# A macaron layer with gated delta attention: three dense PSUM banks, taps by DMA, gates from Exp and Ln

## The chip, the cores and the metric

One Trainium2 chip, all 8 cores. The batch has 8 sequences and each core computes one of them alone, with its own copy of the weights. The metric is device time in microseconds of the slowest core; every execution is one launch. Engines are named as in the profile: PE (TensorE matmul), PEld (its weight loads), DVE (VectorE), ACT (ScalarE), POOL (GpSimd), SP (SyncE, here the issuer of DMAs).

## The reference, cut to what matters

x is 8 x 8192 x 1024; FFN, projections and Wproj are 1024 x 1024, K and V together 1024 x 512.

```
x = x + 0.5 * ffn(layernorm(x))       # ffn: x @ (W + up_aux @ lora_up @ lora_down @ down_aux).T + b
x = x + attn(layernorm(x))
x = x + 0.5 * ffn(layernorm(x))

# attn, H = 16 query heads, HKV = 4 key/value heads, D = 64, K = 4 taps:
q = short_conv(x @ Wq.T, cwq);  k = short_conv(x @ Wk.T, cwk);  v = short_conv(x @ Wv.T, cwv)
beta = sigmoid(x @ Wbeta.T + b_beta);  g = silu(x @ Wgate.T)
gk = -exp(A_log) * softplus(x @ Wgk.T + dt_bias)
q, k = l2norm(q), l2norm(k)
def step(S, inp):                      # over the 8192 tokens, S is 64 x 64 for each head
    qt, kt, vt, bt, gt = inp
    S = S * exp(gt)
    S = S + bt * (kt[:, None] * (vt - kt @ S)[None, :])
    return S, (qt @ S) * D ** (-0.5)
o = o * rsqrt(mean(o * o, axis=-1) + 1e-05) * rms_w
y = (o * g) @ Wproj.T
```

## The kernel before, in words

The 8192 tokens of a core are cut into 64 tiles of 128 tokens (two chunks of 64). All weights lie in SBUF as bf16; W and its low-rank update are added at the start, scaled by 0.5, into `wf`. Six x buffers `xr` of 128 x 1024 f32 hold the residual stream and are loaded and stored by SP.

The work is a software pipeline written out by hand. Loop period p works on five tiles at once: n1 = p+1 (LN1, first FFN, LN2), a = p (projections K/V, Q, gate; the convolutions), q = p-1 (the P stage: decay matrices and the inverse of the 64 x 64 triangular system in levels 0 to 5), s = p-2 (the recurrence over the two chunks, the output norm, the gating), w = p-3 (Wproj, LN3, second FFN, store). Each engine has its own program with the steps of a period in a fixed order, and each step waits on semaphores; nothing is reordered, so a step that waits holds all that is queued behind it on its engine.

**PE and its banks.** Fourteen "dense" groups a period write whole 512-column PSUM banks: `kv, q0, wp0, ckv, wp1, q1, cq0, f10, f11, cq1, g0, f20, g1, f21`. kv, q0, q1, g0, g1 are projections of LN2's output (`feature_major`, L301: 32 matmuls with 128 columns); wp is Wproj, f1 and f2 the FFNs (`token_major`, L293: 8 matmuls with 512 columns); ckv, cq0, cq1 are the short convolutions (`conv`, L310). The groups take turns on two banks `D`: `open_group` waits until the bank's former content has been read (`s_dfree`). The convolution multiplies a diagonal 128 x 128 matrix per tap with a shifted window of `raw`, four taps to a block of 128 channels. Another bank, `TR`, takes the transposes of the LN outputs (L317), those of K and V (L323) and the 8-column product for beta and decay (L457). PE's smaller steps: `p_first` (L333 to L350: K K^T, sums of decays, sums of squares of k and q), `p_e0` (L358), `p_level` (L369 to L384), `p_wk` (L394), `p_kq` (L404), `s_first` (L413 to L421) and `s_second` (L429, L435) for each chunk, sums of squares of o (L521), and the spread of the output norm's factor `cc` over 64 partitions (L555).

**The order on PE late in the period** is: f10, level 5, f11, wk, LN3's transposes, cq1, spread of cc, g0, kq, f20, g1, LN2's transposes, f21; `p_first` of the tile stands at the head of the next period.

**DVE** adds the FFN and Wproj results to xr (`residual`, L620), takes the statistics (bn_stats, L614), does z = product + bias (L687), the gate product (L625), the level sums (L630), U, the states, attn (L658), og (L732), and copies LN2's transposes out (L747). LN1's statistics stand at the head of its period, the f21 residual at the end.

**ACT** normalizes (L760; waits for rstd), copies out LN1's and LN3's transposes (L765), the projections into `raw` (L770), the convolutions (L777), `EE` of each level, K and V transposes (`kvt`, L831), `nWk` (L865). The silu gate is one Tanh per half (L783) and on DVE (th + 1) * D. Dx, ssq, eGx, dec, EGb (L806 to L815) are read from `p_first`'s result; thb, za, ey (L825 to L828) begin beta and the softplus.

**POOL** does rstd of each LN (L890 to L894, with a power), the decay mask products (Dm, bm, DbS, L909 to L913), `ik`, St, Vk, eGK, Kd, the state decay, the softplus as a polynomial of four columns with a drain behind each instruction (L932 to L952), the decay products gkf, gkh, gkl, Rh, Rl, `qt` (L977), `cc` as a power of 16 columns (L986), the FFN bias (`add_bias`, L899), the squares k2 and q2 (L991, L1003) and the three-column halo of `raw`.

**SP** stores a tile once its f21 residual is added, and then loads a new tile into that buffer.

## Time and profile before

| | |
|---|---|
| median of 3 runs | 2958.97 us (2958.63 to 3018.08) |
| profiled execution, span of the slowest core | 2964.2 us |
| spans of the eight cores | 2949.5 to 2964.2 us, granted clock 0.897 to 0.907 |
| DMA | 85.44 MB, mean 29 GB/s; queue of SP 6.7% of 16 engines |

The profiled execution's time is its span; it lies 5 us above the median. The engine totals are averages over all stages; what a step is worth is read from the period in which it stands, from the time at which it starts, and from what ended the idle time before it. The bracket behind a row of the timeline is the idle time of the engine before that instruction and its releaser. PEclk is the granted clock as a share of 2.4 GHz; its two levels here are 1.0 and 0.5.

### The profile page before, as it was taken

Reading aid. Unit: us, or ns where it says so; the run is one execution under the profiler, and the core shown is the slowest. Engines: PE = TensorE matmul, PEld = TensorE weight load, DVE = VectorE, ACT = ScalarE, POOL = GpSimd, SP = SyncE. Lnnn points to the kernel's source line nnn. Section 1 sums busy time; section 2 is a strip of 40 time slices with the busy share of each in tenths; the row PEclk is TensorE's granted clock in tenths of the full one; section 3 lists DMA queues with packets and bytes.
Section 4 is the critical chain, followed back from the end, with each engine's and each line's share of the span. In section 5 each row is a group of like instructions: output and inputs, shape, how many; then the busy total and the mean of one; then the engine's idle time right before and its main releaser. Section 6 shows DMA issues by size and latency. Waiting matters only on the chain.

```text
span 2964.2 us, 89496 instructions; the slowest of 8 cores (2949.5 to 2964.2 us)
## 1 busy us (share of the span) xinstructions
PE 2315.0 (78%) x33244; PEld 1686.5 (57%) x33556; DVE 1306.8 (44%) x2955; ACT 1079.8 (36%) x1986; POOL 1819.5 (61%) x3340
## 2 busy tenths in 40 slices
PE   1578787887887888788888878878878878878876
PEld 0455565665665555556655556656656556656553
DVE  2244444444444444444444444444444444444434
ACT  0233343343333333343343333333333334333331
POOL 0466666666666666666666665666665666666673
PEclk9889999898898898998899898888889899888998
DMA  9100000000000000000000000000000000000000
GB/s 177 37 2 26 21 30 29 17 30 30 16 31 30 16 31 30 16 30 30 16 30 30 16 30 30 19 28 30 20 27 31 20 27 30 23 23 30 23 9 29
DMA packets 27302, 85.44 MB, mean 29 GB/s; under 512 B 5098, under 2 KB 6122, under 8 KB 26880
## 3 DMA queue, kind: packets, MB, share of 16 engines
q1 hardware_dynamic: 21312, 72.04, 6.7%
q0 software_dynamic: 5568, 7.67, 1.8%
...
q14 instruction: 144, 1.18, 0.1%
...
## 4 chain that ended last, share of the span: by engine, by line
PE 27%; POOLq 21%; issue 20%; POOL 18%; DVE 6%; DVEq 4%; DMA 2%; ACT 2%; ACTq 0%; SPq 0%
PE D L301 9%; PE D L293 8%; POOL xr L899 5%; POOL qt L977 4%; PE D L310 3%; DVE xr L620 3%; POOLq L943 3%; POOLq L893 3%; POOLq L945 3%; PE TR L317 2%; POOLq L935 2%; DMA xr<-ffn_WT 2%; POOLq L891 2%; PE O L555 2%; POOLq L933 2%
## 5 line engine op out<-in xcount | busy, mean ns | idle before, releaser
L620 DVE TENSOR_TENSOR xr<-xr,D 128x512 f32<-128x512 f32 x384 | 263.6, 687 | 745.1 <-POOL xr L899 470.8
L293 PE MATMUL D<-wf,hT 128*128 128x512 bf16 x1861 | 523.3, 424 | 26.2 <-issue 20.0
L890 POOL TENSOR_SCALAR rs<-mv 128x1 f32<-128x1 f32 x192 | 43.8, 228 | 771.1 <-DVE mv L614 766.0
L760 ACT ACTIVATE hb<-xr,rs 128x1024 bf16<-128x1024 f32 x192 | 238.2, 1240 | 406.1 <-POOL rs L894 400.1
L293 PEld LDWEIGHTS D<-wf,hT 128*128 128x128 bf16 x2048 | 197.8, 105 | 249.6 <-issue 95.4
L899 POOL TENSOR_TENSOR xr<-xr,biasb 128x1024 f32<-128x1024 f32 x128 | 300.7, 2349 | 3.2 <-ACT hb L760 3.1
L301 PE MATMUL D<-hT,wq 128*128 128x128 bf16 x4096 | 298.6, 240 | 0.0
L765 ACT ACTIVATE hT<-TR 128x1024 bf16<-128x1024 bf16 x128 | 131.1, 1024 | 432.9 <-PE TR L317 428.5
L301 PEld LDWEIGHTS D<-hT,wq 128*128 128x128 bf16 x4096 | 283.1, 110 | 0.2
L301 PE MATMUL D<-hT,wg 128*128 128x128 bf16 x4096 | 280.3, 233 | 0.0
L301 PEld LDWEIGHTS D<-hT,wg 128*128 128x128 bf16 x4096 | 264.4, 106 | 24.6 <-issue 9.2
L310 PE MATMUL D<-raw,dg 128*128 128x128 bf16 x3072 | 241.4, 240 | 5.4 <-DVE xr L620 5.4
L293 PE MATMUL D<-wp,og 128*128 128x512 bf16 x899 | 226.3, 394 | 23.0 <-issue 23.0
L384 PE MATMUL PP<-St,EE 64*64 64x64 bf16 x2560 | 98.2, 197 | 165.7 <-ACT EE L790 164.9
L794 ACT ACTIVATE EE<-PP 128x512 bf16<-128x512 f32 x256 | 152.9, 597 | 193.3 <-PE PP L373 164.0
L310 PEld LDWEIGHTS D<-raw,dg 128*128 128x128 bf16 x3072 | 212.6, 108 | 8.5 <-issue 5.9
L986 POOL TENSOR_TENSOR cc<-vv,half 128x16 bf16<-128x16 f32 x64 | 186.7, 2916 | 0.4 <-DVE vv L714 0.2
L384 PEld LDWEIGHTS PP<-St,EE 64*64 64x64 bf16 x2560 | 70.9, 113 | 194.7 <-issue 194.6
L625 DVE SCALAR_TENSOR_TENSOR gate<-th,D 128x512 bf16<-128x512 f32 x128 | 88.0, 687 | 210.2 <-ACT th L783 210.0
L783 ACT ACTIVATE th<-D 128x512 f32<-128x512 f32 x128 | 76.4, 597 | 281.0 <-PE D L301 281.0
L770 ACT ACTIVATE raw<-D 128x512 bf16<-128x512 f32 x192 | 113.4, 590 | 142.7 <-PE D L301 142.7
L323 PE MATMUL TR<-ident_s,kvc 128*128 128x128 bf16 x256 | 31.2, 260 | 168.7 <-DVE z L687 168.7
...
## 6 DMA issues: line engine op xcount, KB each, us to landing
xr<-x SPq DMA_DIRECT2D x64, 512.0 KB, 3.5
out<-xr SPq DMA_DIRECT2D x64, 512.0 KB, 2.7
xr<-ffn_WT SPq DMA_DIRECT2D x8, 512.0 KB, 8.5
...
biasb<-ffn_b SPq DMA_DIRECT2D x1, 512.0 KB, 6.2
```

The lines of the kernel that those rows point to most:

```text
L293: i = e.matmul(out=D[b][:, :], lhsT=act_T[:, cb, :], rhs=w[:, cb * C + nh * 512: cb * C + (nh + 1) * 512], start=(cb == 0), stop=(cb == 7))
L301: i = e.matmul(out=D[b][:, blk * 128:(blk + 1) * 128], lhsT=w[:, cb * width + (first + blk) * 128: cb * width + (first + blk + 1) * 128], ...
L310: i = e.matmul(out=D[b][:, blk * 128:(blk + 1) * 128], lhsT=dg[:, ((first + blk) * 4 + j) * 128: ((first + blk) * 4 + j + 1) * 128], rhs=r ...
L384: i = e.matmul(out=PA[cr, h * 64:(h + 1) * 64], lhsT=ee[cr, 1, h, :], rhs=St[(k - 1) % 2][cr, h, :], start=True, stop=True)
L620: e.tensor_tensor(out=half, in0=half, in1=D[b][:, :], op=Alu.add).then_inc(s_dfree[b], 1)
L760: e.activation(out=hb[k][:, :], in_=xr[n % XB][:, :], func=Act.Identity, scale=rs[k][:, 1:2], bias=rs[k][:, 2:3]).then_inc(s_hb[k], 1)
L765: e.activation(out=hT[k][:, :, :], in_=TRb[:, :], func=Act.Copy).then_inc(s_hT[k], 1)
L770: e.activation(out=raw[n % 2][:, first:first + 4, 3:131], in_=D[b][:, :], func=Act.Copy)
L794: e.activation(out=EE[k % 2][:, :, :, :], in_=PB[:, :], func=Act.Copy).then_inc(s_EE, 1)
L899: e.tensor_tensor(out=xr[n % XB][:, :], in0=xr[n % XB][:, :], in1=biasb[:, :], op=Alu.add).then_inc(s_xb[k], 1)
L977: i = e.tensor_tensor(out=qt[q % 2][:, p2 * 4:(p2 + 1) * 4, :], in0=qc[q % 2][:, p2 * 4:(p2 + 1) * 4, :], in1=EGb[:, p2, :].unsqueeze(1).b ...
L986: e.tensor_tensor(out=cc[:, :], in0=vv[:, :], in1=half16[:, :], op=Alu.pow).then_inc(s_c, 1)
```

## The change

- The transposes of LN1, LN2 and LN3 become dense groups (`t1`, `t2`, `t3`): 17 turns a period, on three banks D instead of two; the bank `TR` is gone. DVE copies all three out (`rows_of`).
- The convolution reads `tapA` and `tapB`, in which 64 channels and the same channels shifted by one token lie on 128 partitions. SP fills them from `raw` with four DMAs for each of kv, q0 and q1. A matmul then does two taps for 64 channels, into one half of the partitions. V comes out with tokens on the partitions and is not transposed; K still is (`k_transposes`, `kt`).
- The gate's sigmoid is exp(-ln(1 + exp(-x))) on ACT: Relu (a clamp), Exp, Ln, Exp in place, with drains. Softplus and beta use Exp and Ln on ACT and two DVE instructions; the polynomial on POOL is gone. One table set is loaded by hand at the start.
- The sums of squares of q and o go into one [128, 128] block (`s_sums`), cc becomes Ln and Exp on it, and `s_spread` distributes it with 8 matmuls.
- Order: `p_first` of tile a stands between LN2's transposes and f21, in a's own period, with Dx, ssq and one EG (in place of eGx, dec, EGb) on ACT between nWk and the sigmoid of g1; LN1's statistics and rstd are made a period earlier; the second f21 residual is added in the next period; add_bias of LN1 stands ahead of the decay products, squaring q ahead of LN3's rstd.
- At the start, the diagonal weights are built by one DVE instruction instead of 48.

```diff
-        PERIODS = range(-1, NT + 3)
-        DENSE = [("kv", 0), ("q0", 0), ("wp0", -3), ("ckv", 0), ("wp1", -3), ("q1", 0), ("cq0", 0), ("f10", 1),
-                 ("f11", 1), ("cq1", 0), ("g0", 0), ("f20", -3), ("g1", 0), ("f21", -3)]
+        PERIODS = range(-2, NT + 4)
+        DENSE = [("kv", 0), ("q0", 0), ("wp0", -3), ("t1", 1), ("wp1", -3), ("ckv", 0), ("q1", 0), ("cq0", 0),
+                 ("f10", 1), ("f11", 1), ("cq1", 0), ("t3", -3), ("g0", 0), ("f20", -3), ("g1", 0), ("t2", 1), ("f21", -3)]
...
-            def conv(kind, n, first):
+            def conv_channels(b, blks, first):
+                for blk in blks:
+                    for pair in range(2):
+                        for half, tap in enumerate((tapA, tapB)):
+                            i = e.matmul(out=D[b][half * 64:(half + 1) * 64, blk * 128:(blk + 1) * 128],
+                                         lhsT=dg[:, 4 * (first + blk) + 2 * half + pair, :],
+                                         rhs=tap[:, first + blk, 2 * pair:2 * pair + 128],
+                                         start=(pair == 0), stop=(pair == 1))
+                return i
+
+            def conv_q(kind, n, first):
                 b = open_group(kind, n)
-                for blk in range(4):
-                    for j in range(4):
-                        i = e.matmul(out=D[b][:, blk * 128:(blk + 1) * 128],
-                                     lhsT=dg[:, ((first + blk) * 4 + j) * 128: ((first + blk) * 4 + j + 1) * 128],
-                                     rhs=raw[n % 2][:, first + blk, j:j + 128], start=(j == 0), stop=(j == 3))
+                conv_channels(b, range(4), first).then_inc(s_dfull[b], 1)
+
+            def conv_kv(n):
+                b = open_group("ckv", n)
+                conv_channels(b, range(2), 8)
+                for blk in range(2):
+                    for half, tap in enumerate((tapA, tapB)):
+                        for pair in range(2):
+                            h = 2 * blk + half
+                            i = e.matmul(out=D[b][:, 256 + h * 64:256 + (h + 1) * 64],
+                                         lhsT=tap[:, 10 + blk, 2 * pair:2 * pair + 128],
+                                         rhs=dg[:, 4 * (10 + blk) + 2 * half + pair, :],
+                                         start=(pair == 0), stop=(pair == 1))
...
             def transposes(k, n):
+                b = open_group("t" + k, n)
                 for cb in range(8):
-                    i = e.matmul(out=TRb[:, cb * 128:(cb + 1) * 128], lhsT=hb[k][:, cb * 128:(cb + 1) * 128],
+                    i = e.matmul(out=Db[b][:, cb * 128:(cb + 1) * 128], lhsT=hb[k][:, cb * 128:(cb + 1) * 128],
                                  rhs=ident[:, :], start=True, stop=True, is_transpose=True)
...
+
+            def k_transposes(n):
+                for blk in range(2):
+                    i = e.matmul(out=SBb[:, 768 + blk * 128:768 + (blk + 1) * 128],
+                                 lhsT=kvc[n % 2][:, blk * 128:(blk + 1) * 128],
...
+            def s_sums(s):
+                for k, src in enumerate((q2, o2)):
+                    for b in range(2):
+                        for g in range(4):
+                            i = e.matmul(out=SB[32 * g:32 * (g + 1), 384:512], lhsT=gath[:, 32 * b:32 * (b + 1)],
+                                         rhs=src[:, 2 * g + b, :], start=(k == 0 and b == 0), stop=(k == 1 and b == 1))
+                i.then_inc(s_ss, 1)
...
+            def s_spread(s):
+                for b in range(4):
+                    for half in range(2):
+                        hr = slice(half * 64, (half + 1) * 64)
+                        i = e.matmul(out=O[half][:, b * 128:(b + 1) * 128], lhsT=spread[hr, b * 128:(b + 1) * 128],
+                                     rhs=cc[hr, :], start=True, stop=True)
+                i.then_inc(s_cb, 1)
...
-                if live(q):
-                    e.wait_ge(s_R, upto(q))
-                    e.wait_ge(s_q2, upto(q))
-                    e.wait_ge(s_k2, upto(q))
-                    e.wait_ge(s_attn, 2 * upto(q - 1))
-                    p_first(q)
...
+                if live(n1):
+                    e.wait_ge(s_hb["1"], upto(n1))
+                    transposes("1", n1)
...
+                if live(a):
+                    e.wait_ge(s_tap["q1"], 64 * (a + 1))
+                    conv_q("cq1", a, 4)
+                if live(w):
+                    e.wait_ge(s_hb["3"], upto(w))
+                    transposes("3", w)
+                if live(s):
+                    e.wait_ge(s_S32, 2 * (s + 1))
+                    e.wait_ge(s_v, s)
+                    e.wait_ge(s_q2, upto(s))
+                    e.wait_ge(s_o2, 2 * s + 2)
+                    s_sums(s)
+                if live(a):
+                    if a == 0:
+                        e.wait_ge(ldg, 16)
+                    feature_major("g0", a, wg, C, 0)
...
+                    s_spread(s)
                 if live(w):
                     e.wait_ge(s_hT["3"], upto(w))
                     token_major("f20", w, hT["3"], wf, 0)
+                if live(q):
+                    e.wait_ge(s_nWk, upto(q))
+                    e.wait_ge(s_qc, 2 * (q + 1))
+                    p_kq(q)
                 if live(a):
                     feature_major("g1", a, wg, C, 4)
                     e.wait_ge(s_hb["2"], upto(n1))
                     transposes("2", n1)
+                if live(a):
+                    e.wait_ge(s_attn, 2 * upto(q))
+                    e.wait_ge(s_k2, upto(a))
+                    e.wait_ge(s_R, upto(a))
+                    p_first(a)
...
+                e.tensor_tensor(out=gate[n % 2][:, nh * 4:(nh + 1) * 4, :], in0=sg[nh][:, :], in1=D[b][:, :],
+                                op=Alu.mult).then_inc(s_dfree[b], 1)
+
+            def rows_of(k, n):
+                b = bank_of("t" + k, n)
+                e.wait_ge(s_dfull[b], nth("t" + k, n) + 1)
+                e.tensor_copy(out=hT[k][:, :, :], in_=Db[b][:, :]).then_inc(s_hT[k], 1)
+                e.drain().then_inc(s_dfree[b], 1)
...
-                if live(s):
-                    u_of(s, 0)
+                if live(w - 1):
+                    residual("f21", w - 1, 1)
+                    e.drain().then_inc(s_x3, 1)
...
+                    rows_of("3", w)
+                if live(a):
+                    gate_half("g0", a, 0)
+                if live(s):
+                    e.wait_ge(s_cb, upto(s))
                     for half in range(2):
...
                 if live(q):
+                    attn_of(q, 0)
                     attn_of(q, 1)
+                if live(n1):
+                    rows_of("2", n1)
                 if live(a):
                     gate_half("g1", a, 1)
...
+            def sigmoid_of(kind, n, nh):
                 b = bank_of(kind, n)
+                if n >= 1:
+                    e.wait_ge(s_dfree[bank_of(kind, n - 1)], nth(kind, n - 1) + 1)
                 e.wait_ge(s_dfull[b], nth(kind, n) + 1)
-                e.activation(out=th[nh][:, :], in_=D[b][:, :], func=Act.Tanh, scale=0.5).then_inc(s_th, 1)
+                e.activation(out=sg[nh][:, :], in_=D[b][:, :], func=Act.Relu, bias=cst[:, 4:5])
+                e.drain()
+                e.activation(out=sg[nh][:, :], in_=sg[nh][:, :], func=Act.Exp, scale=-1.0, bias=cst[:, 4:5])
+                e.drain()
+                e.activation(out=sg[nh][:, :], in_=sg[nh][:, :], func=Act.Ln, bias=cst[:, 3:4])
+                e.drain()
+                e.activation(out=sg[nh][:, :], in_=sg[nh][:, :], func=Act.Exp, scale=-1.0).then_inc(s_sg, 1)
...
+                    e.activation(out=ze[:, :], in_=za[:, :], func=Act.Exp, scale=-1.0)
+                    e.drain()
+                    e.activation(out=zl[:, :], in_=ze[:, :], func=Act.Ln, bias=cst[:, 3:4]).then_inc(s_zl, 1)
...
+                    e.wait_ge(s_q2, upto(s))
+                    conv_of("cq0", a, qc[a % 2][:, 0:4, :], s_qc)
+                    e.wait_ge(s_kvtr, upto(a))
+                    e.wait_ge(s_KV, upto(q))
+                    e.activation(out=kt[:, :], in_=SBb[:, 768:1024], func=Act.Copy).then_inc(s_kt, 1)
...
+                if live(s):
+                    e.wait_ge(s_ss, upto(s))
+                    e.activation(out=lnv[:, :], in_=SB[:, 384:512], func=Act.Ln, bias=cst[:, 0:1]).then_inc(s_v, 1)
+                    e.drain()
+                    e.wait_ge(s_cb, upto(s - 1))
+                    e.activation(out=cc[:, :], in_=lnv[:, :], func=Act.Exp, scale=-0.5).then_inc(s_c, 1)
+                if live(a):
+                    sigmoid_of("g0", a, 0)
+                if live(n1):
+                    normalize("2", n1)
                 if live(q):
                     e.wait_ge(s_wk, upto(q))
                     e.activation(out=nWk[q % 2][:, :, :, :].rearrange("m p c i -> m c p i"), in_=PPr[:, :, 0:128],
                                  func=Act.Copy, scale=-1.0).then_inc(s_nWk, 1)
+                    e.wait_ge(s_pa, upto(a))
+                    e.wait_ge(s_DbS, upto(a - 1))
+                    e.activation(out=Dx[:, :, :], in_=PA[:, 128:384], func=Act.Exp).then_inc(s_Dx, 1)
+                    e.wait_ge(s_pb, upto(a))
...
+                    e.activation(out=ssq[:, :], in_=PB[:, 392:396], func=Act.Identity, bias=cst[:, 0:1])
+                    e.activation(out=EG[a % 2][:, :], in_=PB[:, 128:392], func=Act.Exp).then_inc(s_pact, 1)
+                    sigmoid_of("g1", a, 1)
...
-                    e.tensor_scalar(out=d, in0=ey[:, :], scalar1=2.0, scalar2=None, op0=Alu.add)
-                    e.drain()
-                    e.tensor_tensor(out=r, in0=d, in1=cst[:, 3:7], op=Alu.pow)
...
-                    e.tensor_scalar(out=pl, in0=pl, scalar1=2.0, scalar2=None, op0=Alu.mult)
-                    e.drain()
+                if live(n1):
+                    add_bias("1", n1)
+                if live(a):
+                    e.wait_ge(s_zs, upto(a))
                     e.wait_ge(s_pb, upto(a - 1))
-                    e.tensor_tensor(out=gkf[:, :], in0=pl, in1=bgrow[:, 8:12], op=Alu.mult)
+                    e.tensor_tensor(out=gkf[:, :], in0=zs[:, 0:4], in1=bgrow[:, 8:12], op=Alu.mult)
...
+                    e.wait_ge(s_ss, upto(s - 1))
+                    e.tensor_tensor(out=q2[:, :, :], in0=qc[s % 2][:, :, :], in1=qc[s % 2][:, :, :],
+                                    op=Alu.mult).then_inc(s_q2, 1)
+                if live(w):
+                    rstd("3", w)
+                if live(q):
+                    e.wait_ge(s_kt, upto(q))
+                    e.tensor_tensor(out=eGK[:, :], in0=kt[:, :], in1=rp(EG[q % 2][:, 256:260]), op=Alu.mult)
+                    e.tensor_tensor(out=Kd[q % 2][:, :], in0=kt[:, :], in1=rp(EG[q % 2][:, 260:264]), op=Alu.mult)
+                    e.tensor_tensor(out=Vk[q % 2][:, :], in0=kvc[q % 2][:, 256:512], in1=rp(ik[:, :]),
+                                    op=Alu.mult).then_inc(s_KV, 1)
...
-                    e.tensor_tensor(out=cc[:, :], in0=vv[:, :], in1=half16[:, :], op=Alu.pow).then_inc(s_c, 1)
-                if live(n1):
-                    add_bias("1", n1)
...
+            def taps(kind, n):
+                first = FIRST[kind] * HALO
+                size = 4 * HALO
+                src = raw[n % 2][:, :, :].rearrange("q b t -> q (b t)")
+                e.wait_ge(s_raw[kind], n + 1)
+                for half, tap in enumerate((tapA, tapB)):
+                    hr = slice(half * 64, (half + 1) * 64)
+                    dst = tap[:, :, :].rearrange("q b t -> q (b t)")
+                    e.dma_start(out=dst[0:64, first:first + size],
+                                in_=src[hr, first:first + size]).then_inc(s_tap[kind], 16)
+                    e.dma_start(out=dst[64:128, first:first + size - 1],
+                                in_=src[hr, first + 1:first + size]).then_inc(s_tap[kind], 16)
```

## Rows read from the trace of the kernel before

**Rows 1.** The page's first part: busy us, share of the span and instructions.

```profile
PE 2315.0 (78%) x33244; PEld 1686.5 (57%) x33556; DVE 1306.8 (44%) x2955; ACT 1079.8 (36%) x1986; POOL 1819.5 (61%) x3340
```

**Rows 2.** The page's chain that ended last, by engine (a q is its sequencer).

```profile
PE 27%; POOLq 21%; issue 20%; POOL 18%; DVE 6%; DVEq 4%; DMA 2%; ACT 2%; ACTq 0%; SPq 0%
```

**Rows 3.** The kvt copy's instructions, one per tile: count, durations, first and last start.

```profile
L831 ACT ACTIVATE kvt<-TR x64: 578/597/599, 137.1 to 2899.3; 128x512 bf16<-128x512 bf16 x64
```

**Rows 4.** The chain in order of time, 1500 to 1600 us: start, us, what.

```profile
1511.72 2.35 POOL xr L899
...
1532.32 0.68 POOL DbS L913
...
1554.17 2.35 POOL xr L899
```

**Rows 5.** PE's timeline, two turns around 1550 us: start, us, instructions.

```profile
1518.07 0.64 PE L555 MATMUL O<-ident_s,cc 128*64 128x128 bf16 x16
1518.63 1.96 PE L301 MATMUL D<-hT,wg 128*128 128x128 bf16 x32
1520.53 0.41 PE L404 MATMUL PP<-qc,kvc 64*64 64x256 bf16 x8
...
1526.66 0.25 PE L333 MATMUL PP<-kvc 64*64 64x64 bf16 x8
...
1527.95 0.31 PE L413 MATMUL SB<-Vk,TT 64*64 64x64 bf16 x4
...
1533.84 0.38 PE L323 MATMUL TR<-ident_s,kvc 128*128 128x128 bf16 x4 [2.64 <-DVE z L687]
1534.06 2.65 PE L301 MATMUL D<-hT,wq 128*128 128x128 bf16 x32
...
1578.03 1.95 PE L301 MATMUL D<-hT,wq 128*128 128x128 bf16 x32
...
1582.26 0.29 PE L413 MATMUL SB<-Vk,TT 64*64 64x64 bf16 x4
...
1582.94 1.07 PE L310 MATMUL D<-raw,dg 128*128 128x128 bf16 x16
1583.94 0.22 PE L369 MATMUL PP<-EE 64*64 64x64 bf16 x2
...
1592.09 1.67 PE L293 MATMUL D<-wf,hT 128*128 128x512 bf16 x7 [0.16 <-issue]
```

**Rows 6.** Windows of 2 us: stretch, PE busy, granted clock, DMA share, GB/s.

```profile
1536.00:1538.00 2.00, 1.67 (x17) 0.50 0.00 0
```

**Rows 7.** Groups by line and shape: busy us, mean ns of one, idle before.

```profile
L760 ACT ACTIVATE hb<-xr,rs 128x1024 bf16<-128x1024 f32 x192 | 238.2, 1240 | 406.1 <-POOL rs L894 400.1 <-issue 6.0
...
L625 DVE SCALAR_TENSOR_TENSOR gate<-th,D 128x512 bf16<-128x512 f32 x128 | 88.0, 687 | 210.2 <-ACT th L783 210.0
...
L783 ACT ACTIVATE th<-D 128x512 f32<-128x512 f32 x128 | 76.4, 597 | 281.0 <-PE D L301 281.0
...
L555 PEld LDWEIGHTS O<-ident_s,cc 128*64 128x64 bf16 x1024 | 50.9, 163 | 12.9 <-issue 12.6
...
L865 ACT ACTIVATE nWk<-PP 128x256 bf16<-128x256 f32 x64 | 24.2, 378 | 17.3 <-PE PP L394 17.3
```

**Rows 8.** ACT's timeline: the drain between za and ey, and EGb.

```profile
1533.90 0.19 ACT L826 ACTIVATE za<-z 128x4 f32<-128x4 f32 x1
1534.16 0.20 ACT L828 ACTIVATE ey<-za 128x4 f32<-128x4 f32 x1
...
1572.60 0.40 ACT L815 ACTIVATE EGb<-PP 128x256 bf16<-128x256 f32 x1
```

**Rows 9.** The page's DMA issues: count, KB each, median us from issue to landing.

```profile
xr<-x SPq DMA_DIRECT2D x64, 512.0 KB, 3.5
out<-xr SPq DMA_DIRECT2D x64, 512.0 KB, 2.7
```

**Rows 10.** SP's timeline: one issue of a store.

```profile
1440.65 0.34 SPq L1024 DMA_DIRECT2D out<-xr  x1
```

More of the change, by code:

```diff
@@ L49, in host_constants @@
     m["sel2"] = sel.astype(bf)
+    gather = np.zeros((128, 2, 32), np.float32)
+    for e in range(2):
+        for r in range(2):
+            gather[r * 64:(r + 1) * 64, e, 2 * e + r] = 1.0
+    m["gath"] = gather.reshape(128, 64).astype(bf)
+    spread = np.zeros((128, 4, 128), np.float32)
+    for half in range(2):
+        for b in range(4):
+            for r in range(2):
+                spread[64 * half + 32 * (b // 2) + 2 * (b % 2) + r, b, r * 64:(r + 1) * 64] = 1.0
+    m["spread"] = spread.reshape(128, 512).astype(bf)
     cst = np.zeros((128, 8), np.float32)
@@ L170, in build_program @@
         q2 = sb("q2", [128, 8, 128], BF16)
-        ssq = sb("ssq", [128, 20], F32)
-        eGx = sb("eGx", [128, 8], F32)
-        dec = [sb(f"dec{i}", [128, 2, 2], F32) for i in range(2)]
+        ssq = sb("ssq", [128, 4], F32)
+        EG = [sb(f"EG{i}", [128, 264], F32) for i in range(2)]
         rk2 = sb("rk2", [128, 4], F32)
@@ L176, in build_program @@
         ik = sb("ik", [128, 4], F32)
-        sqq = [sb(f"sqq{i}", [128, 16], F32) for i in range(2)]
         Dx = sb("Dx", [128, 4, 64], BF16)
@@ L181, in build_program @@
         DbS = sb("DbS", [128, 4, 64], F32)
-        EGb = sb("EGb", [128, 2, 128], BF16)
-        kvt = sb("kvt", [128, 512], BF16)
         Vk = [sb(f"Vk{i}", [128, 256], BF16) for i in range(2)]
@@ L767, in raw_of @@
-            def raw_of(kind, n, first):
+            def raw_of(kind, n):
                 b = bank_of(kind, n)
                 e.wait_ge(s_dfull[b], nth(kind, n) + 1)
-                e.activation(out=raw[n % 2][:, first:first + 4, 3:131], in_=D[b][:, :], func=Act.Copy)
+                e.activation(out=raw[n % 2][:, FIRST[kind]:FIRST[kind] + 4, 3:131], in_=D[b][:, :],
+                             func=Act.Copy).then_inc(s_raw[kind], 1)
                 e.drain().then_inc(s_dfree[b], 1)
-                e.drain().then_inc(s_raw, 1)
```

560 lines of the change are left out of this document (249 added, 311 removed).

## The prediction

> **What bounds the kernel now.** I read four views, in this order. The busy totals [rows 1] show that no engine is full: PE has work in 78% of the span, POOL in 61%, DVE in 44%, ACT in 36%. The chain that ended last [rows 2] then says that the time is not one engine's: PE holds 27% of it, POOL and its sequencer together 39%. The first and the last kvt copy, one per tile and 64 in all, give the turn [rows 3]: (2899.3 - 137.1) / 63 = 43.84 us, and 2964.2 - 2762.2 = 202 us lie outside these 63 turns. Followed through one turn, the chain is a ring that closes on add_bias of LN1 on POOL, at 1511.72 and again at 1554.17 [rows 4]: add_bias, residuals and statistics on DVE, a stretch of PE, then rstd, the decay mask, the softplus polynomial, the query scaling, rstd, the power for cc and again add_bias, nearly all of it on POOL. PE only follows: it stands 2.64 us for z [rows 5], and after that wait its clock was granted at half level [rows 6]. So two things decide what the change is worth: whether the POOL ring is cut, and which ring is the longest after it.
>
> **What leaves the ring.** The polynomial (some twenty POOL instructions with a drain behind each) becomes one Ln on ACT and two DVE instructions of four columns; cc becomes Ln and Exp on ACT; add_bias stands ahead of the decay products instead of behind them; statistics and rstd of LN1 are made a period earlier; squaring q moves ahead of rstd of LN3. POOL loses the polynomial and cc and gains nothing, so I let POOL no longer set the turn, and check that below. What takes its place I find by walking the new order, with PE at full clock, from the first matmul of kv to the first of the next kv.
>
> **Stretch A, kv to the end of g0 (PE dense).** From the start of q0 to that of f10, before's PE ran almost without a wait: 1578.03 to 1592.09, 14.06 us, and f10 itself takes some 1.75 (seven recorded matmuls 1.67) [rows 5]: 15.8 in all. The same groups stand there in the new order, and the sums of squares in it have 16 matmuls before and after. To it come: kv 1.9 and g0 1.9 (a group of 32: 1518.63 to 1520.53 [rows 5]); the first chunk's halves of the recurrence 0.68 (1582.26 to 1582.94) and half of the 1.0 between the conv and the next dense group, 0.5; f11 1.75; the last level and the key transposes, some 0.25; t3 0.45; cq1. A conv group takes 1.00 now (1582.94 to 1583.94). After it, its 16 matmuls have a stationary operand of 64 columns and alternate between the halves of the array. The nearest row is the broadcast of cc, which has just that shape (128*64, 128 columns, 16 of them, alternating): 1518.07 to 1518.63, 0.56 us [rows 5]. Bounds are 0.56 and 1.00; I take 0.57, since the form is the same. That is -0.85 for two groups in the stretch and +0.57 for cq1. Sum: 15.8 + 3.8 + 1.18 + 1.75 + 0.25 + 0.45 + 0.57 - 0.85 = 22.95. Two waits remain: e0 needs EE, which comes after bb, two products on POOL (0.68 for DbS [rows 4], as much for bm) and one on DVE, 2.5 behind the gate product that also releases kv, while kv lasts 1.9: 0.6 late. And g0's bank waits 0.15 for the residual of f11. A = 23.7.
>
> Column tiling and weights: the Trainium skill, "TensorEngine Tiling (Array Packing)", Restrictions and Gotchas, says that column tiling excludes fast weight loading. The trace's weight loads of that shape are indeed longer, 163 ns [rows 7], though 16 of them passed in 0.56 us; by the rule alone the time would be the third rival's below.
>
> **Stretch B, end of g0 to the next kv.** Call the end of g0 zero. The gate was one Tanh of 597 ns [rows 7]; it becomes Relu, Exp, Ln, Exp with drains. Three passes carry a bias by pointer: normalize has two pointers and takes 1240 ns for 1024 columns, where EGb and Tanh (256 columns 0.40, 512 columns 0.60) extrapolate to 1.0, so one costs some 0.1 [rows 7, 8]. A drain costs 0.07: za ends at 1534.09 and ey starts at 1534.16 [rows 8]. A ladder is 3 x 0.69 + 0.60 + 3 x 0.07 = 2.88. Bounds: 2.4 (four bare passes, no drain) and 4.0 (1.0 each); I take 2.9. ACT runs in order: ladder of g0 0.15 to 3.05, normalize of LN2 to 4.2, nWk (0.38 [rows 7]) to 4.5. PE has done wk, the spread and f20 by 2.2 and waits there for nWk until 4.7: **a new wait of 2.5 us**, and g1, t2, the start of the next tile's P stage and f21 are queued behind it. Then kq 0.35, g1 1.9, t2 0.45: 7.4. p_first waits for attn on DVE, which has done the gate product (0.69 [rows 7]), og, the f20 residual and, behind kq, the four attn products by about then: 7.45. p_first took 1.29 (1526.66 to 1527.95 [rows 5]), less 0.3 for the q sums that leave it: 8.45. f21 ends at 10.2. ACT does Dx, ssq and EG behind p_first, and EG (0.40 [rows 8]) ends at 9.3; only then comes the ladder of g1, to 12.1, then the gate product on DVE, to 12.9. The next kv needs g1's bank (turns 14 and 17 of three banks), so it starts at 13.1: **a second new wait of 2.7 us** on PE, with everything queued behind it. Three banks don't help here, as the bank is held by the ladder. B = 13.1.
>
> Off the path by this walk: the two LN copies that DVE takes over (they run while PE does other groups, with 0.5 us or more to spare; without that cover 0.7 each); cc's two ACT passes (done 1 us ahead of g0's end); the taps. Each conv now reads copies of raw that SP makes with four DMAs. An issue takes 0.34 [rows 10], so the fourth leaves 1.4 after raw; a landing lies between nothing beyond that and the 2.7 of an output store or 3.5 of an input load, both eight times larger [rows 9]. I take 2.0, nearest to the store. conv comes 5 to 9 us after raw, so 3.4 is hidden; with 3.5 the margin of cq1 is nil. The taps wait behind the output store on SP, which itself waits for the f21 residual; that is done before raw of q0.
>
> **The sum.** At full clock a turn is 23.7 + 13.1 = 36.8 us. Clock: the wait of 2.64 us before q0 left that group at 2.65 us in one turn and 1.95 in the next [rows 5], and the two us behind at half level [rows 6]: 1.4 lost, or nothing. I put 0.7 on each of two new waits of that length, bounds 0 and 1.4 each: 38.2. Outside the 63 turns I take 190 of the 202 us: the diagonal weights are built by one instruction instead of 48, and the two first periods lose the same links. 63 x 38.2 + 190 = 2597; the profiled execution's span lies 5 above the median of the runs shown, so **2590**.
>
> **The rivals.**
> - Warm clock and short ladders. With no half level after the waits and ladders of 2.5 the turn is 36.0: 2453. For it: half of the waits of this length cost nothing. Against: two a turn. 0.12.
> - Dearer ladders. If a pass with its drain is 1.0, each ladder is 1.1 longer, both lie on the ring: 40.4, 2730. For it: no row shows four dependent passes over 512 columns. 0.12.
> - Column halves that don't overlap. At 16 x 0.163 = 2.6 a conv, three times 2.0 more: 44.3, 2976, within 2% of now. Against it is the row of the same shape. 0.03.
> - POOL keeps the ring, so the change does not do what it says. From bb, POOL has mask products, ik, St, add_bias, the decay, Sdec, q2, rstd of LN3 and three products before KV, some 17 us; kt on ACT waits for KV, and the second half of the recurrence on PE waits for kt, with 0.3 to spare in my walk. POOL 3 us later gives 41.2, 2780. 0.08.
> - Slower than before: the tap DMAs run one behind the other. Twelve a turn, with store and load, are 12d + 6.2; at d = 3.5 that is 48.2 a turn, 3222. It takes over from d = 2.67 (38.2) and is slower than now from 3.13. Against it: the 16 engines are nearly idle now, and a store of eight times the size lands in 2.7. 0.04.
>
> **How the numbers follow.** The forecast case (2500 to 2690) has 0.61. The range takes in the first two rivals, 2440 to 2750, and leaves out 0.15. Some 2% is what a measurement here can tell from no change: faster by more than that 0.93, within it 0.03, slower 0.04.
>
> **What would show it.** Right: kvt's successor (kt) every 38 us; PE standing some 2.5 us ahead of kq, released by nWk, and some 2.7 ahead of kv, released by the gate product; a conv group at 0.6; POOL below 60% and out of the chain. Wrong: PE waiting at a conv for a DMA, at the second half of the recurrence for kt, or a granted clock well away from 0.9.

## The result

The changed kernel takes 2563.1 us (median of 4 runs), against 2958.8 for the kernel before (4 runs): a ratio of 0.865, 95% interval 0.862 to 0.868; one of the four runs of either kernel was in the slow state, which the ratio leaves out. The forecast was 2590, the range 2440 to 2750. The profiled execution has a span of 2561.3 us on its slowest core and a granted clock of 0.942 there.

**The profile after.** From the page: the busy totals (they answer to [rows 1]), the granted clock in 40 slices, and the chain that ended last, by engine ([rows 2]).

```profile
PE 2111.1 (82%) x32404; PEld 1500.7 (59%) x32404; DVE 1378.7 (54%) x3035; ACT 1233.1 (48%) x2306; POOL 1318.5 (51%) x1996
...
PEclk9889999999999999999999999999999999999997
...
PE 68%; ACT 16%; issue 5%; DVE 3%; DMA 3%; ACTq 2%; POOL 1%; DVEq 0%; POOLq 0%; SPq 0%
```

POOL and its sequencer held 39% of the chain and now hold 1%: the ring that closed on add_bias is gone. PE holds 68% and ACT 16%, where it held 2.

The turn, from ik on POOL, which runs once per tile (in place of [rows 3]; first and last start):

```profile
L981 POOL TENSOR_TENSOR ik<-ssq,cst_s x64: 1019/1022/1028, 128.7 to 2496.7; 128x4 f32<-128x4 f32 x64
```

(2496.7 - 128.7) / 63 = 37.59 us instead of 43.84, and 2561.3 - 63 x 37.59 = 193 us lie outside. All turns below are worked out in this way from ik.

PE's timeline through one turn, the dense groups at its ends and each instruction that waited for something (it answers to [rows 5]):

```profile
1404.77 2.41 PE L323 MATMUL D<-hT,wkv 128*128 128x128 bf16 x32 [2.81 <-DVE gate L684]
1407.38 0.42 PE L397 MATMUL PP<-id_s,EE 64*64 64x64 bf16 x8 [0.20 <-issue]
1407.74 2.78 PE L323 MATMUL D<-hT,wq 128*128 128x128 bf16 x32
...
1429.13 0.26 PE L433 MATMUL PP<-TT,eGK 64*64 64x64 bf16 x8
...
1430.73 1.89 PE L315 MATMUL D<-wf,hT 128*128 128x512 bf16 x8 [1.02 <-DVE hT L690]
1433.92 0.41 PE L443 MATMUL PP<-qc,kvc 64*64 64x256 bf16 x8 [1.30 <-ACT nWk L930]
...
1442.39 2.48 PE L323 MATMUL D<-hT,wkv 128*128 128x128 bf16 x32 [2.81 <-DVE gate L684]
```

Read from the last line backwards: kv waits 2.81 us for the gate product, kq waits 1.30 for nWk, and f20 1.02 for VectorE's copy of the transposed LN3. wk (L433) starts where g0 ends; from kv to there it is 1429.13 - 1404.77 = 24.36, from there to the next kv 13.26. Behind kv's wait stand two groups at the low clock (half of 2.4 GHz): 2.61 from the start of kv to e0 instead of 1.9, and q0 with 2.78 instead of 1.96.

What ACT does in the second of these stretches, in order of time:

```profile
1429.30 0.69 ACT L843 ACTIVATE sg<-D,cst_s 128x512 f32<-128x512 f32 x1 [0.79 <-PE D L323]
1430.06 0.72 ACT L845 ACTIVATE sg<-sg,cst_s 128x512 f32<-128x512 f32 x1
1430.85 0.72 ACT L847 ACTIVATE sg<-sg,cst_s 128x512 f32<-128x512 f32 x1
1431.64 0.63 ACT L849 ACTIVATE sg<-sg 128x512 f32<-128x512 f32 x1
1432.18 1.23 ACT L822 ACTIVATE hb<-xr,rs 128x1024 bf16<-128x1024 f32 x1
1433.31 0.36 ACT L930 ACTIVATE nWk<-PP 128x256 bf16<-128x256 f32 x1
...
1438.15 0.38 ACT L943 ACTIVATE EG<-PP 128x264 f32<-128x264 f32 x1
1438.42 0.69 ACT L843 ACTIVATE sg<-D,cst_s 128x512 f32<-128x512 f32 x1
```

A ladder, the four passes that make the sigmoid of one half of the gate, is 2.97 us (1429.30 to 1432.27). nWk is behind one and LN2, and the second ladder is behind EG although g1's bank was full some 2 us earlier (g1 ends at 1436.2).

### The profile page after: what moved, and what is told of

The parts are those of the page before. It is cut to its first block, busy times and chain, and to the rows that moved or that the text cites. A ratio compares the mean times of both kernels' runs of the same rounds, so it can differ in the third digit from the quotient of the medians.

```text
span 2561.3 us, 87446 instructions; the slowest of 8 cores (2556.3 to 2561.3 us)
## 1 busy us (share of the span) xinstructions
PE 2111.1 (82%) x32404; PEld 1500.7 (59%) x32404; DVE 1378.7 (54%) x3035; ACT 1233.1 (48%) x2306; POOL 1318.5 (51%) x1996
## 4 chain that ended last, share of the span: by engine, by line
PE 68%; ACT 16%; issue 5%; DVE 3%; DMA 3%; ACTq 2%; POOL 1%; DVEq 0%; POOLq 0%; SPq 0%
PE D L323 26%; PE D L315 17%; PE D L358 4%; ACT sg L845 4%; ACT sg L847 4%; PE D L332 3%; ACT hb L822 3%; DMA xr<-ffn_WT 3%; PE PP L408 2%; PE PP L423 2%; PE PP L412 2%; ACT sg L843 2%; ACT sg L849 2%; DVE gate L684 2%; ACTq L844 1%
## 5 line engine op out<-in xcount | busy, mean ns | idle before, releaser
L315 PE MATMUL D<-wf,hT 128*128 128x512 bf16 x2048 | 493.0, 384 | 66.4 <-DVE hT L690 66.4
L323 PE MATMUL D<-hT,wkv 128*128 128x128 bf16 x2048 | 187.4, 274 | 168.6 <-DVE gate L684 168.6
L684 DVE TENSOR_TENSOR gate<-sg,D 128x512 bf16<-128x512 f32 x128 | 88.0, 688 | 392.5 <-ACT sg L849 392.5
L323 PEld LDWEIGHTS D<-hT,wkv 128*128 128x128 bf16 x2048 | 173.5, 126 | 172.4 <-issue 172.4
L323 PEld LDWEIGHTS D<-hT,wg 128*128 128x128 bf16 x4096 | 234.3, 99 | 19.7 <-issue 13.1
L976 POOL TENSOR_TENSOR Dm<-Dx,maskI_s 128x256 bf16<-128x256 bf16 x64 | 42.9, 670 | 311.3 <-ACT Dx L935 311.3
L677 DVE BATCH_NORM_STATS2 st<-xr 128x6 f32<-128x512 f32 x256 | 177.8, 694 | 25.2 <-issue 1.3
L978 POOL TENSOR_TENSOR bm<-maskN_s,bb 128x256 f32<-128x256 f32 x64 | 39.2, 612 | 246.3 <-DVE bb L734 246.3
L690 DVE COPY hT<-D 128x1024 bf16<-128x1024 bf16 x192 | 130.6, 680 | 55.1 <-PE D L358 54.4
L315 PEld LDWEIGHTS D<-wp,og 128*128 128x128 bf16 x1024 | 97.1, 98 | 94.6 <-issue 1.7
```

The source lines that it names most:

```text
L315: i = e.matmul(out=D[b][:, :], lhsT=act_T[:, cb, :], rhs=w[:, cb * C + nh * 512: cb * C + (nh + 1) * 512], start=(cb == 0), stop=(cb == 7))
L323: i = e.matmul(out=D[b][:, blk * 128:(blk + 1) * 128], lhsT=w[:, cb * width + (first + blk) * 128: cb * width + (first + blk + 1) * 128], ...
L677: e.bn_stats(out=st[k][:, nh * 6:(nh + 1) * 6], in_=xr[n % XB][:, nh * 512:(nh + 1) * 512])
L684: e.tensor_tensor(out=gate[n % 2][:, nh * 4:(nh + 1) * 4, :], in0=sg[nh][:, :], in1=D[b][:, :], op=Alu.mult).then_inc(s_dfree[b], 1)
L690: e.tensor_copy(out=hT[k][:, :, :], in_=Db[b][:, :]).then_inc(s_hT[k], 1)
```

## The experiments

Each ran beside the kernel before on one chip; the ratios are to that kernel, so that 0.865 is the change itself. Where a diff stands, it is against the changed kernel unless said otherwise, cut to what matters and partly put in words.

**1. Is it the ladders?**

```diff
-   Relu(D) -> sg; Exp; Ln; Exp      (each with a drain)
+   Exp(D) -> sg
```

> The kernel after the change, with each gate ladder of ScalarE (Relu, Exp, Ln, Exp with drains, about 2.9 us) cut to its last kind of pass alone: one Exp of the bank (about 0.7 us). It leaves out the rest of the sigmoid, so its output is not the reference's; all waits and all other work stand as they were. Theory (the ring is PE in order with two ladders in it): each ladder is 2.2 us shorter, both lie on the ring, so PE's waits for nWk and for the gate product go nearly whole (1.3 + 1.0 + 2.8 a turn in the trace), less what stands next, e0's 0.6: a turn of 37.6 - 4.8 = 32.8, and another 0.5 to 0.7 for the cold group behind kv: 32.2 to 32.8, 2220 to 2260 us. Rival A (GpSimd's chain is close behind, with nothing to spare at kt): PE's stretch to the second chunk waits for kt instead and the turn does not come under 36: 2460 or more. Rival B (the ladder is hidden, the waits are due to other work of ScalarE): under 20 us gained.

Measured: 2267.9 us, 0.765 (0.761 to 0.770), a turn of 32.95, 8 us above the range expected. What PE waits for in all, over the span (us, times, longest), first in the changed kernel, then in this one:

```profile
PE D L323 <- DVE gate L684: 168.6, 60, 3.2
PE PP L443 <- ACT nWk L930: 84.8, 63, 4.5
PE D L315 <- DVE hT L690: 66.4, 61, 1.5
```

```profile
PE D L315 <- DVE hT L690: 66.1, 61, 1.4
PE PP L397 <- DVE EE L744: 48.8, 64, 3.1
...
PE D L323 <- DVE gate L684: 27.7, 60, 0.8
...
PE PP L443 <- ACT nWk L924: 4.7, 2, 2.5
```

kq's wait goes, kv's falls to 0.5 a turn, and the clock rises to 0.985: the ladders are on the ring. Next come f20's wait for the copy, which stays as it was (I had counted it among those that go), and e0's for EE, 0.76 a turn. GpSimd is not yet in the way.

**2. nWk ahead of the first ladder.**

```diff
+   nWk copy
    sigmoid_of("g0"); normalize("2")
-   nWk copy
```

> Only the order of two steps on ScalarE: the nWk copy ahead of the ladder of g0 and of LN2's normalization. Nothing is left out. Theory: PE's wait ahead of kq goes (1.3 us a turn), the wait of f20 for VectorE's copy of LN3 (1.0) and nWk itself (its input wk is there 0.5 after g0) become late: ScalarE begins the ladder some 0.9 later, so LN2 and t2 are 0.4 to 0.9 later and the second ladder stays behind EG. Gain 0.7 to 1.7 us a turn: 2460 to 2520 us. Rival (t2 is what sets the time then, since LN2 comes behind the ladder on ScalarE): the wait moves from kq to t2 whole, and the time is unchanged within 15 us of 2563.

Measured: 2591.5, 0.874 (0.867 to 0.881): no gain, and outside what either theory gave. It is 1.1% above the change, but the intervals of the two ratios overlap. PE's timeline in this kernel:

```profile
1404.31 0.41 PE L443 MATMUL PP<-qc,kvc 64*64 64x256 bf16 x8
...
1408.83 0.26 PE L375 MATMUL PP<-kvc 64*64 64x64 bf16 x8 [1.77 <-DVE attn L723]
```

kq no longer waits, but p_first does, 1.77 us, for attn on VectorE. There the four attn products stand behind the gate product of g0, og and the f20 residual, and the gate product waits for the ladder. The wait was moved along the same chain (ladder, gate product, og, residual, attn), which I had not followed on VectorE.

**3. The second ladder ahead of Dx, ssq and EG.**

```diff
+   sigmoid_of("g1")
    Dx; ssq; EG
-   sigmoid_of("g1")
```

> Only the order on ScalarE: the ladder of g1 ahead of Dx, ssq and EG of the same tile. Nothing is left out. Theory: the ladder starts when g1's bank is full, some 2.1 us earlier against now, so the wait of 2.8 us ahead of kv shrinks to about 0.7; Dx and EG come 0.8 later, which moves the mask products on GpSimd, bb and e0 back by as much, so e0's wait grows by 1 to 2 us out of the 2.1 gained. 0.5 to 2.1 us a turn: 2430 to 2530 us. Rival (the decay chain Dx, EG, mask products, kt on GpSimd is as critical as the gate): what kv gains is lost whole at e0 or at kt, 2550 to 2600 us.

Measured: 2379.8, 0.803 (0.799 to 0.807), a turn of 34.62, more than expected. PE's timeline:

```profile
1406.54 1.95 PE L323 MATMUL D<-hT,wkv 128*128 128x128 bf16 x32 [0.71 <-DVE gate L684]
1409.19 0.31 PE L397 MATMUL PP<-id_s,EE 64*64 64x64 bf16 x8 [0.70 <-DVE EE L744]
1409.43 1.96 PE L323 MATMUL D<-hT,wq 128*128 128x128 bf16 x32
```

kv's wait fell from 2.81 to 0.71, as reckoned, and e0 now waits 0.70. What I had left out is the clock: kv and q0 take 1.95 and 1.96 again, and the granted clock of the span is 0.985. The faster kv gains nothing by itself, as e0 then waits for EE: e0 starts 2.65 after kv here (1409.19 - 1406.54) and 2.61 in the changed kernel. From the start of kv to the end of q0 it is 4.85 here and 5.75 there. So of the 2.97 us saved a turn 2.1 are the wait and 0.9 the clock.

**4. Both orders, and LN3's copy ahead of LN1's statistics.**

```diff
+   nWk copy                                   # ScalarE, as in 2
    sigmoid_of("g0"); normalize("2")
-   nWk copy
+   sigmoid_of("g1")                           # as in 3
    Dx; ssq; EG
-   sigmoid_of("g1")
+   rows_of("3")                               # VectorE
    bn_stats and stats of LN1
-   rows_of("3")
```

> The orders of the two kernels above together, and VectorE's copy of the transposed LN3 ahead of LN1's statistics, so that f20 does not wait for it. Nothing is left out. Theory: the gains of both add up, as the two waits lie in series on PE: 2563 less the sum of the two gains and up to 40 more for f20's wait, about 2260 to 2400 us, faster than both kernels. Rival (one shared chain on ScalarE or GpSimd behind both waits): no better than the better of the two, over 2430 us.

Measured: 2401.9, 0.809 (0.803 to 0.814): not better than the third alone, so the two gains do not add. VectorE in this kernel, then PE:

```profile
1407.99 0.69 DVE L684 TENSOR_TENSOR gate<-sg,D 128x512 bf16<-128x512 f32 x1 [2.09 <-ACT sg L849]
1408.60 1.28 DVE L800 TENSOR_TENSOR og<-O,tg 128x512 bf16<-128x512 f32 x2
1409.80 0.68 DVE L672 TENSOR_TENSOR xr<-xr,D 128x512 f32<-128x512 f32 x1
1410.39 1.41 DVE L723 TENSOR_TENSOR attn<-PP,Dm 128x256 bf16<-128x256 f32 x4
```

```profile
1406.56 0.41 PE L443 MATMUL PP<-qc,kvc 64*64 64x256 bf16 x8
...
1412.16 0.32 PE L375 MATMUL PP<-kvc 64*64 64x64 bf16 x8 [2.34 <-DVE attn L723]
1413.59 2.82 PE L315 MATMUL D<-wf,hT 128*128 128x512 bf16 x8
```

kq is done by 1406.97, yet attn starts at 1410.39, behind three steps that have nothing to do with it; p_first waits 2.34 us, and f21 behind it runs at the low clock (2.82).

**5. The kernel before, with a light GpSimd.**

```diff
-   softplus polynomial (ey -> pl)          # kernel before
-   gkf = pl * bgrow ; cc = pow(vv, half)
+   gkf = ey * bgrow ; cc = vv * half
```

> The kernel before the change, with nothing but GpSimd's work made lighter: the softplus polynomial is left out (the decay input is taken from e^-|z| directly) and the power of cc is a multiplication; its output is not the reference's. Its banks, its full-width conv, its single Tanh for a gate and its order stay. Theory (GpSimd's ring alone held the turn of 43.84): the polynomial, some 7 us of POOL a turn, leaves the ring, and the turn falls by 5 to 7.2, to 36.6 to 38.8: 2500 to 2650 us, as much as the whole change brought. Rival (the gain of the change came from the conv's column halves, the third bank and the copies moved to VectorE): less than 100 us gained, over 2860.

Measured: 2536.1, 0.855 (0.853 to 0.858), a turn of 37.15. The page's totals and chain, to be read beside [rows 1, 2]:

```profile
PE 2231.3 (88%) x33556; PEld 1608.7 (64%) x33556; DVE 1305.9 (52%) x2955; ACT 1060.7 (42%) x1986; POOL 1332.7 (53%) x2124
...
PE 74%; DVE 6%; issue 6%; POOLq 4%; POOL 3%; DMA 3%; DVEq 2%; ACT 1%; SPq 0%; ACTq 0%
```

POOL's share of the chain falls from 39% to 7%, and the time by 14% with the old banks, the old conv and the old single Tanh. This kernel drops the polynomial and the power for cc, where the change moves them to ScalarE and VectorE; so freeing GpSimd of this work is by itself worth at least what the whole change brought.

**6. The polynomial back on GpSimd.**

```diff
    e.wait_ge(s_zs, upto(a))
+   softplus polynomial, zs -> scratch         # the instructions of before
    gkf; gkh; gkl; Rh; Rl
```

> The kernel after the change, with the polynomial's twenty-odd GpSimd instructions put back at their place ahead of the decay products, on scratch tiles that nobody reads; nothing is left out. Theory (GpSimd has nothing to spare ahead of kt, which the second half of the recurrence waits for): KV and kt come some 7 us later and PE waits for kt, so that the turn grows by 5 to 7.5: 43 to 45, 2890 to 3030 us, all of the gain gone. Rival (GpSimd's ring was not the limit, or is far from it now, with half of its time idle): the 7 us are hidden in its idle time, 2560 to 2620.

Measured: 2941.6, 0.992 (0.990 to 0.995), a turn of 43.45: the gain is gone but for 0.8% of the time. GpSimd's first row of the block and the decay product behind its last; then PE's wait:

```profile
1431.98 0.24 POOL L995 TENSOR_SCALAR sp<-zs 128x4 f32<-128x4 f32 x1 [0.25 <-DVE zs L757]
...
1439.92 0.20 POOL L1018 TENSOR_TENSOR gkf<-zs,bgrow_s 128x4 f32<-128x4 f32 x1 [0.21 <-issue]
```

```profile
PE SB L476 <- ACT kt L913: 235.2, 62, 4.9
```

7.9 us more on GpSimd (1431.98 to 1439.92) make the turn 5.9 longer, with GpSimd busy in 56% of the span: PE waits 3.8 us a turn for kt, which waits for KV on GpSimd. The other 2.1 of the 5.9 are clock: PE's busy time rises from 2111.1 to 2241.7 us for the same work, and f11 behind the wait for kt takes 3.60 instead of 1.90. In the changed kernel GpSimd stands idle ahead of the state decay, and 1.13 us ahead of LN3's rstd; in this one it waits at neither place:

```profile
1416.20 0.40 POOL L1002 TENSOR_TENSOR Sdec<-S,EG 128x128 f32<-128x128 f32 x1 [2.94 <-DVE S L711]
```

```profile
1448.84 3.60 PE L318 MATMUL D<-wf,hT 128*128 128x512 bf16 x8
```

So of the 7.9 these idle times took 4.1, and 3.8 came out as the wait.

**7. Two banks instead of three.**

```diff
-ND = 3
+ND = 2
```

> The kernel after the change with two dense banks instead of three; nothing is left out. Every group then waits until the group two places ahead of it is read. Theory: most banks are read by a short copy within the next group, but g1's ladder holds its bank until the gate product (5 us from g1's end), so f21, two places behind g1, waits for it and what stands behind f21 is not hidden, and f20 waits for t3's copy, g1 for g0's ladder: +1.5 to 4 us a turn, 2660 to 2820 us. Rival (the third bank is what the gain rests on): over 2900. Rival (banks never bind, as kv's wait is the ladder's): within 25 us of 2563.

Measured: 2770.0, 0.934 (0.932 to 0.936), a turn of 40.81. PE's timeline:

```profile
1432.32 3.57 PE L315 MATMUL D<-wf,hT 128*128 128x512 bf16 x8 [4.73 <-DVE gate L684]
```

f21 needs g1's bank and stands 4.73 us for its ladder, then runs at the low clock. The third bank is worth 207 us here: it lets f21 run under the ladder. Only the last part of that wait, kv's, it can't cover.

**8. The three orders, and attn ahead of the gate product.** The fourth experiment, and on VectorE:

```diff
+   attn_of(q, 0); attn_of(q, 1)
    gate_half("g0"); og; residual("f20")
-   attn_of(q, 0); attn_of(q, 1)
```

> The kernel with both orders of ScalarE and LN3's copy first (2402 us), and one step more: VectorE's attn products ahead of the gate product of g0, og and the f20 residual. Nothing is left out. Theory: in the 2402 us kernel the start of the P stage waits 2.3 us a turn for attn, which stands behind those three steps (0.69 + 1.28 + 0.68) on VectorE, though kq is done before them; then that wait goes, and the half clock of f21 behind it (2.82 instead of 1.89): 2402 - 63 x (2.3 + 0.9) = 2200, or, where e0 or t2 then waits up to 1 us, 2260. Rival (the gate product, og and f20's residual are now late in their turn by the 1.4 us of attn, and t2, wp0 or f21 waits for them): 2330 to 2400.

Measured: 2217.6, 0.748 (0.747 to 0.750), a turn of 32.13; 0.865 of the changed kernel (0.748 / 0.865). It is the fastest of the kernels here. What PE still waits for:

```profile
PE PP L397 <- DVE EE L744: 50.6, 64, 3.9
...
PE D L358 <- DVE gate L684: 23.2, 60, 0.4
PE D L315 <- DVE xr L672: 12.2, 60, 0.2
```

The waits for kq, f20, p_first and kv are gone; what is left comes to 0.8, 0.4 and 0.2 us a turn, and PE is busy in 91% of the span. No work was taken out: the 345 us were in the order of four steps on two engines. The fourth step alone, on the changed kernel, was not run.

**9. The conv's halves one after the other.**

```diff
-   for blk: for pair: for half
+   for half: for blk: for pair
```

> The kernel after the change, with the order of the 16 matmuls of a conv group changed: all that write the lower 64 rows first, then all that write the upper 64, instead of alternating. Nothing is left out. Theory (a group takes 0.57 us because matmuls that alternate between the two column halves run beside each other): the group takes between 1.0 (the full-width group of before) and 2.6 (16 weight loads of 163 ns one behind the other), for two and a half groups a turn: +1 to +5 us a turn, 2630 to 2880 us. Rival (short loads and short matmuls pipeline anyway, the alternation is worth nothing): 2550 to 2575.

Measured: 2588.8, 0.872 (0.869 to 0.876), between the two theories. In the changed kernel cq1 starts at 1425.77 and the transposes behind it at 1426.35: 0.58 us. Here:

```profile
1435.08 0.47 PE L332 MATMUL D<-tapA,dg 128*64 128x128 bf16 x5
...
1435.92 0.62 PE L358 MATMUL D<-ident_s,hb 128*128 128x128 bf16 x8
```

0.84. Alternation is real but worth 0.26 a group, and even without it 16 matmuls pass in 0.84. Their weight loads in this kernel:

```profile
L332 PEld LDWEIGHTS D<-tapB,dg 128*64 128x64 bf16 x1280 | 79.3, 109 | 0.3 <-issue 0.3
```

A load is 109 ns, not the 163 of [rows 7], which the spread of cc alone showed; 16 of them one behind the other would be 1.7, so they are not queued in that way. The Trainium skill, "TensorEngine Tiling (Array Packing)", Restrictions and Gotchas, says that column tiling and fast weight loading exclude each other; the full-width loads of V's conv (L349) take 98 ns, so the narrow ones are little longer here, and by these rows they don't set the time of a group.

**10. LN3's copy earlier, alone.**

```diff
+   rows_of("3")                               # VectorE
    bn_stats and stats of LN1
-   rows_of("3")
```

> The kernel after the change, with one step on VectorE moved: the copy of the transposed LN3 ahead of LN1's statistics of a later tile (1.5 us). Nothing is left out. Theory (f20's wait of 1.0 us for this copy costs nothing, since kq behind it waits for nWk anyway): f20 starts 1.0 earlier and the wait ahead of kq grows from 1.3 to 2.3; the time stays at 2550 to 2575 if PE's clock is as before, and rises by some 0.7 to 1.4 us a turn, to 2605 to 2650, if the one wait of 2.3 is followed by half clock, which the two of 1.0 and 1.3 were not. Rival (the copy lies on the path that sets the time): a gain of 0.5 to 1.0 us a turn, 2500 to 2530.

Measured: 2565.2, 0.865 (0.862 to 0.867): no change.

```profile
1431.95 1.90 PE L315 MATMUL D<-wf,hT 128*128 128x512 bf16 x8
1436.22 0.41 PE L443 MATMUL PP<-qc,kvc 64*64 64x256 bf16 x8 [2.37 <-ACT nWk L930]
1436.57 1.96 PE L323 MATMUL D<-hT,wg 128*128 128x128 bf16 x32
```

f20's wait turns into a longer one ahead of kq, 2.37 instead of 1.30, and g1 behind it still takes 1.96: the clock stays. In experiment 4 a wait of 2.34 was followed by the low clock. There PE had come from t2 and a short wait, here from g0 and f20.

**11. The two copies on ScalarE instead of VectorE.**

```diff
-   rows_of("1"), rows_of("3")                 # VectorE, tensor_copy
+   activation(Copy) behind square_of(s, 0) and behind cq1's copy
```

> The kernel after the change, with the copies of the transposed LN1 and LN3 out of their bank made by ScalarE instead of VectorE, LN1's behind the first square, LN3's behind the copy of cq1. Nothing is left out. Theory (where these copies run doesn't matter, both engines have idle time there): LN1's copy falls in an idle time of 2.0 us of ScalarE; LN3's pushes the two passes for cc back by some 0.7 to 1.0 and the ladder of g0 by 0 to 0.3: 2555 to 2585 us. Rival (ScalarE is on the ring there, so each copy of about 1.0 lengthens it): 1 us a turn or more, 2620 to 2690.

Measured: 2565.9, 0.865 (0.863 to 0.868): no change. Which engine empties the bank decides nothing while neither copy is on the ring.

**12. Every tap DMA twice.**

```diff
-   dst = tap
+   for dst in (scratch, tap): two dma_start each
-   wait_ge(s_tap[kind], 64 * (a + 1))
+   wait_ge(s_tap[kind], 128 * (a + 1))
```

> The kernel after the change, with every tap DMA made twice: each of the 12 a turn also copies the same bytes to a tile that nobody reads, ahead of the real one, and the conv waits for both. Nothing is left out. Theory (the taps are hidden, but with little to spare: the fourth of q1 is issued 2.4 us behind raw and lands 2.1 later, 1.0 to 1.3 ahead of cq1): four more issues of 0.6 make them land 1.0 to 1.5 after cq1 could start, and PE waits that long ahead of cq1, with g0 and its ladder behind it: +1 to 2 us a turn, 2620 to 2700. Rival A (transfers run one behind the other, as the slow case of the prediction had it): 24 x 2 a turn are over 48 us, 3000 or more. Rival B (there is much to spare): within 15 us of 2563.

Measured: 2801.9, 0.944 (0.941 to 0.948), a turn of 41.4, more than the theory gave. The last of SP's eight issues for one group, then the first matmul of cq0 and of cq1 on PE:

```profile
1441.55 0.60 SPq L1076 DMA_DIRECT2D tapB<-raw  x1
```

```profile
1438.13 0.22 PE L333 MATMUL D<-tapA,dg 128*64 128x128 bf16 x1 [1.82 <-DMA tapB<-raw]
...
1445.27 0.22 PE L333 MATMUL D<-tapA,dg 128*64 128x128 bf16 x1 [1.83 <-DMA tapB<-raw]
```

In this turn both cq0 and cq1 wait 1.8 us; over the span such waits come to 190.6 us, 3.0 a turn. I had reckoned with cq1 alone; q0's issues stand behind kv's eight and the store on SP. The median landing is still 2.1 us after its issue, so the transfers don't run one behind the other. It is SP's queue that is short, at 0.6 an issue.

## Why the prediction was right, and where it missed

- **The POOL ring bound the kernel before.** Right, and shown: without the polynomial and the power for cc the kernel before falls to a turn of 37.15. With the polynomial the changed one goes back to 43.45, there by the wait for kt and not by add_bias.
- **Stretch A, 23.7.** Measured 24.36, of which 1.5 is the low clock of kv (2.61 to e0 for 1.9) and q0 (2.78 for 1.96); 22.9 without it, where the sum was 22.95. e0's wait of 0.6 isn't seen, as the slow kv covers it; it is there (0.70) where kv runs at full clock, in experiment 3. By the 0.9 of that experiment the stretch would be 23.5 at full clock, with e0's wait in it. g0's wait for its bank isn't there. A conv group takes 0.58, for 0.57.
- **Stretch B, 13.1.** Measured 13.26. Ladder 2.97 for 2.88; nWk done at 4.54 for 4.5; EG at 9.40 for 9.3; kv as said. The second wait is 2.81 for 2.7 (the walk's own times, f21's end at 10.2 and kv at 13.1, give 2.9; the 8-column product for beta and decay, which it leaves out, stands in between).
- **The wait ahead of kq, 2.5.** It is two, 1.02 and 1.30, since f20 waits for VectorE's copy of LN3. The step that failed is "0.5 us or more to spare" for the copies: LN1's statistics of a later tile stand ahead of it on VectorE, and I had not counted their 1.5 us. It cost nothing, since the wait for nWk covers it (experiment 10).
- **The clock, 0.7 for each of two waits.** This term failed, in its parts and in its sum: the two groups behind kv's wait are 1.5 longer, and nothing is lost behind kq's. That 1.5 is near 1.4 is chance. And it is not what the clock costs: the prediction added kv's clock to e0's wait, where the slow kv only fills the time for which e0 would wait, so that 0.9 a turn is left (experiment 3) where 1.4 was put. The windows of 2 us of the changed kernel (stretch, busy PE, PEld, DVE, ACT, POOL, then the clock), around kv and behind kq:

```profile
1406.00:1408.00 2.00, 1.80 (x24) 1.50 (x22) 0.45 (x2) 0.60 (x1) 2.00 (x3) 0.52 0.02 4
...
1434.00:1436.00 2.00, 2.00 (x39) 1.80 (x39) 2.00 (x6) 0.00 (x0) 0.00 (x0) 1.00 0.03 8
```

- **The taps.** Landing 2.0 to 2.1, as taken, but counted from the start of the issue; hidden, as said. The issue was mis-sized, 0.34 for 0.46 to 0.58. The store's own issue, the row I took it from, is 0.51 in the changed kernel, between the tap issues. The fourth issue of q1 starts 1.8 after raw and ends 2.4 after it, where 1.4 was said; it lands 3.9 after raw for 3.4, so the margin ahead of cq1 is about 1.2 us, and experiment 12 shows it used up.
- **"Three banks don't help here."** Right for kv's wait only; they hide f21 under the ladder (experiment 7).
- **The rivals.** GpSimd's small margin was real, and not exceeded: it is out of the chain, but experiment 6 shows that some 4 us of its idle time could be used and not 8. The column halves overlap enough; the 163 ns behind that rival are one line's, the conv's loads take 109. The tap transfers run beside each other.
- **The sum.** 63 x 37.59 + 193 against 63 x 38.2 + 190: the 0.6 a turn, 38 us, is some 0.5 by which the clock cost less and 0.2 by which stretch A at full clock was shorter, less 0.16 in stretch B. The forecast also took the span to lie 5 above the median; it lies 2 below it here.

Open: why a wait of 2.37 us ahead of kq leaves the clock up and one of 2.34 ahead of p_first does not. No run varied what comes before the wait at equal length.

## What to carry over

When a ring is cut, walk the next one along every engine that is in it, in that engine's order: here the second ring was set by where a few steps stood on ScalarE and VectorE, and moving four of them was worth 345 us on top of the 396 of the change. Moving one waiting step forward can hand the wait to the next consumer of the same chain (experiment 2) or change nothing (10), and it can pay by itself (3, 183 us); each step is followed to its next consumer first. An idle share says little of cover: GpSimd, idle half of the time, could take 4 us a turn and not 8.

## What the runs showed of the chip

- Of the 2.97 us a turn from shortening kv's wait, 0.9 were clock: the two groups behind a wait of 2.81 us ran in part at the low level (0.52 of full in the window from 1406), those behind a wait of 0.71 at the full one. The groups themselves became 1.5 shorter, but 0.6 of that went into e0's wait for EE.
- An issue on SP of a copy of 64 partitions costs 0.46 to 0.60 us, and the store's issue, unchanged itself, rose from 0.34 [rows 10] to 0.51 with the tap issues around it on SP. Why is open.
- In a ladder a ScalarE pass over 512 columns takes 0.69 to 0.72 us in the three passes with a bias by pointer and 0.63 in the one without, and follows the one before it, drain and all, every 0.76 to 0.79 us.
